# Selective-scan kernel: the decay tiles move from two PSUM banks to four slots of SBUF

## What was changed

The two PSUM banks for decays are given up. A region `DECAY` of four slots of 512 columns is added to the SBUF arena, which grows by 2048 columns. ScalarE writes step s to slot s % 4 and waits for the scan two units back instead of one unit back; the copy of the carried state moves with that wait. The scan takes its decays from the SBUF slot.

```diff
-        arena = sb("arena", [P, 28448])
+        arena = sb("arena", [P, 30496])
...
+        DECAY = region(28448, [4, BANK])
...
                         for half in range(DT):
-                            if u:
-                                act.wait_ge(*scanned(2 * (u - 1) + half + 1))
-                                keep_state(u - 1, half)
+                            if u >= 2:
+                                act.wait_ge(*scanned(2 * (u - 2) + half + 1))
+                                keep_state(u - 2, half)
                             a = VEC[f"Al{g.params}"][0] + N_STATE * half + n
-                            nc.scalar.activation(ps[:, DECAY_BANK[half], 0:g.n], DELTA[:, g.slot, half, 0:g.n], ACT.Exp, bias=zero_b[:],
+                            nc.scalar.activation(DECAY[:, (2 * u + half) % 4, 0:g.n], DELTA[:, g.slot, half, 0:g.n], ACT.Exp, bias=zero_b[:],
                                                  scale=vecs[:, a:a + 1]).then_inc(decay.sem, 1)
...
-                            ins = nc.vector.tensor_tensor_scan(H[:, s % 4, g.n * i:g.n * i + g.n][:, w], ps[:, DECAY_BANK[half], 0:g.n][:, w],
+                            ins = nc.vector.tensor_tensor_scan(H[:, s % 4, g.n * i:g.n * i + g.n][:, w], DECAY[:, s % 4, 0:g.n][:, w],
                                                                DBX[:, s % 3, 0:g.n][:, w], start, ALU.mult, ALU.add)
```

More of the change, by code:

```diff
@@ L125 @@
 LN_DVE_AT = [sum(LN_DVE[:i]) for i in range(NG + 1)]
-B_BANK, C_BANK, DECAY_BANK, Y_BANK, AUX_BANK = (0, 1), 2, (3, 4), (5, 6), 7
+B_BANK, C_BANK, Y_BANK, AUX_BANK = (0, 1), 2, (5, 6), 7
 def build(nc, t):
@@ L252, in build @@
         S_PROJ = region(15104, [CT, C])
-        assert taken[0] <= 28448
+        assert taken[0] <= 30496
         ps = ctx.enter_context(nc.psum_tensor("ps", [P, 8, BANK], F32))
```

## The computation

```python
def _ssm(x, xw, dtw, dtb, Al, Dv, g, be):
    ...
    delta = jax.nn.softplus(jnp.einsum('blr,dr->bld', dts, dtw) + dtb)
    A = -jnp.exp(Al)
    dA = jnp.exp(delta[..., None] * A)                    # the decays
    dBx = delta[..., None] * Bs[:, :, None, :] * xt[..., None]
    def step(h, inp):
        da, dbx, c = inp
        h = h * da + dbx                                  # the scan
        return (h, jnp.einsum('bdn,bn->bd', h, c))
    ...
```

## The kernel as it stood

| what | value |
|---|---|
| median of three runs | 7086.03 us |
| profiled execution, its own time | 7085.31 us |
| its span in the trace | 7083.3 us |
| busy: PE / DVE / ACT / POOL | 82% / 71% / 47% / 40% |
| VectorE scans, L1076 | 2048 instructions, 1718.1 us busy, 96.0 us idle before them |
| GpSimd products, L1312 | 1536 instructions, 1756.3 us busy, 2592.4 us idle before them |
| ScalarE decays, L918 | 1536 instructions, 1032.4 us busy, 464.6 us idle before them |
| first 900 us: mean of a scan of 512, 256, 64 columns | 1245, 674, 273 ns |
| first 900 us: mean of a GpSimd product of 512, 128 columns | 1275, 488 ns |
| window 1900 to 2060 us, inside one image's scans: busy DVE, POOL | 152.79, 94.96 us of 160 |

### Its profile

The page is one execution under the profiler, slowest core; times in us unless marked ns, Lnnn a source line. Parts: engine busy times, 40 slices in busy tenths (PEclk is TensorE's granted clock), DMA queues, the critical chain, the costliest instruction groups (busy, mean ns, idle before and its releaser), DMA issues. The chain is left out here.

```text
span 7083.3 us, 56097 instructions
## 1 busy us (share of the span) xinstructions
PE 5798.5 (82%) x17024; PEld 2468.1 (35%) x17024; DVE 5021.5 (71%) x6410; ACT 3306.3 (47%) x5078; POOL 2826.9 (40%) x1988
## 2 busy tenths in 40 slices
PE   6769987699876997779977799777997779977799
PEld 3323433234332343323433234332343323433244
DVE  3995659956598565986569865697647976479764
ACT  2653346533465334653346533465434643356443
POOL 0552415524154342543325433253423534236252
PEclk9889988899988999889988899888998899988999
DMA  3000010000000000000000000000000000000000
GB/s 109 1 0 6 4 56 1 0 6 24 36 1 6 1 24 36 1 6 0 24 36 1 6 1 24 36 1 6 1 24 36 1 6 1 24 36 1 6 1 36
DMA packets 21289, 111.52 MB, mean 16 GB/s; under 512 B 1992, under 2 KB 2912, under 8 KB 16352
## 3 DMA queue, kind: packets, MB, share of 16 engines
q1 hardware_dynamic: 20928, 107.33, 4.1%
HBM read 90.54 MB, written 16.78 MB: 15 GB/s over the span
## 5 line engine op out<-in xcount | busy, mean ns | idle before, releaser
L1312 POOL TENSOR_TENSOR arena<-arena 128x512 f32<-128x512 f32 (+1 forms) x1536 | 1756.3, 1144 | 2592.4 <-DVE arena L1076 1713.7
L1076 DVE TENSOR_TENSOR_SCAN arena<-ps,arena 128x512 f32<-128x512 f32 (+2 forms) x2048 | 1718.1, 860 | 96.0 <-DVE arena L1062 34.3
L1323 POOL TENSOR_TENSOR arena<-arena 128x1024 f32<-128x1024 f32 x448 | 1070.4, 2389 | 1548.6 <-ACT arena L990 1496.8
L569 PE MATMUL ps<-arena,ident 128*128 128x512 f32 (+1 forms) x3072 | 1582.3, 645 | 20.2 <-POOL arena L1312 14.6
L918 ACT ACTIVATE ps<-arena,zero_b,vecs 128x512 f32<-128x512 f32 (+2 forms) x1536 | 1032.4, 678 | 464.6 <-DVE arena L1076 457.2
L553 PE MATMUL ps<-arena,sel 96*128 96x512 bf16 (+2 forms) x768 | 285.6, 374 | 760.8 <-DVE arena L1062 757.2
L990 ACT ACTIVATE arena<-ps,zero_b 128x1024 f32<-128x1024 f32 x512 | 561.9, 1114 | 637.7 <-PE ps L701 625.8
L1062 DVE TENSOR_TENSOR arena<-arena,ps 128x512 f32<-128x512 f32 (+2 forms) x1536 | 827.8, 539 | 10.8 <-PE ps L553 10.7
L569 PEld LDWEIGHTS ps<-arena,ident 128*128 128x128 f32 x3072 | 634.3, 224 | 540.5 <-issue 252.2
L1219 DVE TENSOR_REDUCE maxima<-ps 128x1 f32<-128x1024 f32 x512 | 607.7, 1221 | 253.0 <-PE ps L678 248.4
L699 PE MATMUL ps<-qk_parts 128*128 128x512 f32 x2048 | 629.6, 430 | 24.6 <-DVE arena L1232 14.8
(11 more groups left out here) (151 smaller groups left out, 6757.4 us busy)
## 6 DMA issues: line engine op xcount, KB each, us to landing
arena<-in_x SPq DMA_DIRECT2D x34, 1024.0 KB, 10.2
arena<-in_c SPq DMA_DIRECT2D x16, 1024.0 KB, 6.8
arena<-in_fc SPq DMA_DIRECT2D x8, 2048.0 KB, 13.4
out<-arena SPq DMA_DIRECT2D x32, 512.0 KB, 2.8
arena<-in_proj SPq DMA_DIRECT2D x9, 1024.0 KB, 5.9
arena<-in_fc SPq DMA_DIRECT2D x1, 4096.0 KB
wqkv<-in_qkv SPq DMA_DIRECT2D x1, 3072.0 KB
arena<-in_sel SPq DMA_DIRECT2D x1, 1536.0 KB
```

The costliest lines, as they stand in the source:

```text
L569: pe.matmul(ps[:, Y_BANK[half], 0:g.width], ident[:], HC[:, s % 3, 0:g.width], start=n == 0, stop=n == N_STATE - 1)\
L1076: ins = nc.vector.tensor_tensor_scan(H[:, s % 4, g.n * i:g.n * i + g.n][:, w], ps[:, DECAY_BANK[half], 0:g.n][:, w], DBX[:, s % 3, 0:g.n][ ...
L1312: nc.gpsimd.tensor_tensor(hc, h, c, ALU.mult).then_inc(weighed.sem, 1)
L1323: nc.gpsimd.tensor_tensor(sums, PR[:, 0, :] if kt == 1 else sums, PR[:, i % 4, :], ALU.add).then_inc(den_pool.sem, 1)
```

## Timing with the edit

New time over old: 1.1127, so slower.

The changed kernel takes 7884.98 us (median of 4 runs, 7878.29 to 7891.34) against 7086.14 us before: a ratio of 1.1127 with a 95% interval of 1.1108 to 1.1146, or 799 us more. The profiled execution took 7891.34 us, its span is 7889.4 us. A line was added ahead of the functions, so L1076 of before is L1077 after, L1312 is L1313, L918 is L919 and L1062 is L1063.

What follows compares the result with a forecast made beforehand. VectorE was taken to set the pace in the scans, busy 152.79 of 160 us. Added costs of 750, 256 and 64 us, together 1070, on 7086 gave 8156, rounded to 8150 us; range 7960 to 8340.

Steps and rivals of the forecast that it cites:

- an all-SBUF instruction of VectorE, L1043: Trace of before: 128x128 beside a GpSimd product took 1.00 us, L1045 of the same shape 0.29 us; so the two exclude one another.
- they take over two nanoseconds a column: Rival at the scans: such a scan does not hold GpSimd off as L1043 does; about 7045 us, chance of faster 0.08.
- the product of GpSimd unnoticed: In the scans of before, GpSimd's product of 1.27 us was said to run beside VectorE's scan unnoticed.
- The cost of a blocked step: Scans of 512 columns: product 1.27, gap 0.08 and most of a scan 1.15 make 2.5 us, 0.73 us more each.
- a period of 2.5 us: 256 steps of two scans of 256 columns: period from 1.50 to 2.5 us, 256 us in all.
- the surplus: Scans of 512 columns: 0.73 us more in each of 1024 steps, 750 us.
- a steady stretch: 160 us of scans before: VectorE busy 152.79 us, one scan of 512 columns starting 1.77 us after the last.
- those of 256 columns: 256 steps of two scans of 256 columns, claimed to cost 256 us more.
- those of 64 columns: 256 steps of 64 columns, estimated at 0.25 us more each, 64 us together.
- these 96 us: VectorE's idle time before its scans in the kernel before, 96.0 us in all, the little that could be won.
- a step of 2.4 to 2.6 us: Time of a step of product, gap and most of a scan, said to give 7960 to 8340 us.
- little to be had: Removing ScalarE's wait for the scan of the unit before: VectorE idled only 96.0 us before its scans.

## Review

### Why the prediction was right in its cause and too high in its size

**The main cause, shown.** With the decays in SBUF each scan has two SBUF operands, and such a scan and a GpSimd product that reads SBUF cannot run at the same time. The busy time of the scans grew by 827 us, from 1718.1 to 2545.2 us, while the kernel became 799 us slower. With GpSimd's product cut to one column and the decays still in SBUF, the scans of 512 columns fell back from a mean of 1813 to 1246 ns and the kernel took 6969.53 us; with the same cut and the decays in PSUM it took 6950.25 us, so that the move costs 19 us there instead of 799. With the full product and the decays still in SBUF, but the drive moved to PSUM, they took 1243 ns and the kernel 7327.46 us. So it needs both: the pair of SBUF operands, and the product beside it. Every product here both reads and writes SBUF, so no run tells which of the two counts.

**The evidence was in the trace of before.** The forecast read it off an all-SBUF instruction of VectorE, L1043, that took 1.00 us for 128 columns beside a product and ended 0.14 us behind it, where its twin took 0.29 us. The same holds for the scans, although they take over two nanoseconds a column: every blocked scan of 512 columns ended 1.07 to 1.09 us behind the end of a product. The Trainium skill, page "SBUF — State Buffer", section "SBUF: two separate sides", says that whichever of the two starts first gets the shared pair of ports for the whole instruction, and that the other is fully blocked. The traces agree that either can block the other: beside a product a scan took 1.92 instead of 1.28 us, and with the product cut to one column, 0.19 us when free, one took 1.13 us beside a scan. That the first to start wins does not always fit the recorded starts: 11 products of one column start 0.36 or 0.37 us ahead of a scan and still end with it.

The forecast called the product of GpSimd unnoticed in the kernel before. For the scans that is so, but not for the all-SBUF instructions between them: with the product cut to one column and the decays left in PSUM, these became 140 us shorter, from 390 to 250 us.

**The cost of a blocked step was sized right.** The forecast was 2.5 us for a step of product and scan, 0.73 us more than the 1.77 us between two scans of the kernel before. The median distance from one scan of 512 columns to the next, with only a drive between, is 2.43 us in the trace of after, against 1.75 in that of before. Of the 1008 scans of 512 columns that the timeline lists singly, 798 took 1.96 us in the mean, 0.72 us more than the 1246 ns of before. For two scans of 256 columns the forecast was a period of 2.5 us as well, and the median is 2.47.

**The step that failed: the surplus was taken for all 1024 steps of 512 columns, 0.73 us in each, 750 us in all.** Not every step is blocked. The other 210 of the 1008 scans took 1.26 us in the mean, as before, and 194 of them stand directly behind an instruction of VectorE other than the drive: softplus, split, norm or upsampling work that is woven into the scans. While such work runs the product gets done, wholly or nearly. Of the 798 blocked scans 776 stand directly behind a drive. The forecast had read a steady stretch and multiplied it by all steps. The scans of 512 columns therefore grew by 581 us of busy time instead of 750; those of 256 columns by 204 instead of 256, where 39 of 256 pairs ran unblocked in 1.3 us; those of 64 columns by 42 instead of 64. That is 827 us instead of 1070.

**A term left out of the sum.** The idle time before the scans fell from 96.0 to 40.0 us. The forecast named these 96 us but booked none of it as a gain; it was 56 us less. With one SBUF slot for each half and ScalarE's old wait it fell as well, to 52.0 us, so most of this gain does not come from the deeper ring. The scans' 827 us less these 56 are 771 of the 806 us between the profiled executions. Together the two errors put 8150 us, and the lower end of 7960 us, above the measured 7884.98 us.

**The range.** It was said to follow from a step of 2.4 to 2.6 us. By the forecast's own sum such a step gives 8025 to 8280 us and not 7960 to 8340. Either way it spread only the cost of a step, and never the number of steps that pay it.

**The deeper ring is worth nothing that can be measured here.** With one SBUF slot for each half and ScalarE's old wait the kernel took 7878.25 us, a ratio of 1.1117 (1.1099 to 1.1136) against 1.1127 (1.1108 to 1.1146) for the whole change. ScalarE waited for 464.6 us before the decays in the kernel before, but of VectorE's idle time before the scans only 31 us is put down to the decays there. As the forecast said, there was little to be had.

### What to carry to other kernels

Before moving an operand of a VectorE instruction from PSUM to SBUF, count that instruction's other SBUF operands and look for a GpSimd instruction reading SBUF beside it: in this kernel the second SBUF operand cost 0.72 us in each scan that met a product. The trace of the unchanged kernel shows the price, in all-SBUF instructions whose duration stretches to the end of a GpSimd instruction; the wait hides in the duration, not in the idle time. The same look tells what a kernel pays already: here it was 140 us before any change. When a cost is multiplied by a count, ask in how many of the places the two engines really meet, and let the range spread over that count as well.

### What the runs showed that was not expected

- The mean granted clock of TensorE was 0.87 of full speed over the run with the change and 0.913 before. In 160 us of scans it was busy for 100.51 us at a clock of 0.80 (2100 to 2260 us, after) against 113.95 us at 0.85 (1900 to 2060 us, before). The matmuls that add up the states took 729 instead of 645 ns in the mean. They were not what the scans waited for, and no run here tells what lowered the clock.
- With the product cut to one column, the kernel with decays in SBUF is 19 us slower than the one with decays in PSUM (6969.53 against 6950.25 us), although its scans wait 8 us less. 15 of these us lie in a wait after the scans, in the norms ahead of attention (L1179, 204.9 us of idle time before it against 190.1). The kernels with four slots show 198.8 to 204.9 us there, those with the old wait 189.9 to 193.0. In the kernel with decays in SBUF and the cut product this wait is 9.29 us in some places and 7.59 us in others. Eight of the matmuls that TensorE does in the meantime differ by as much:

```profile
549.32 5.40 PE L635 MATMUL ps<-wqkv,arena 128*128 128x512 f32 x8 [1.91 <-DVE arena L1179]
```

```profile
1410.45 3.70 PE L635 MATMUL ps<-wqkv,arena 128*128 128x512 f32 x8 [1.91 <-DVE arena L1179]
```

The mean granted clock was 0.89 of full speed from 546 to 562 us, around the first row, and 1.00 from 1407 to 1421.5 us, around the second. So the longer wait goes with a lower clock; why the clock falls there in one kernel and not in the other is left open.
